# Attention softmax of a ViT layer: sign turned in the copy of the scores, maxima by a reduction, the mix scaled on GpSimd

**Profile.** One profiled execution on the slowest core, in us unless ns is written; L12 is line 12 of the kernel. 1 busy time (PEld: TensorE's weight loads), 2 busy tenths in 40 slices (PEclk: granted clock), 3 DMA queues, 4 the chain that ended last, 5 costly groups with the idle time before them and its releaser, 6 DMA issues.

```text
span 570.5 us, 10346 instructions; the slowest of 8 cores (562.7 to 570.5 us)
## 1 busy us (share of the span) xinstructions
PE 472.4 (83%) x2598; PEld 341.9 (60%) x2598; DVE 456.0 (80%) x2375; ACT 283.5 (50%) x910; POOL 175.6 (31%) x344
## 2 busy tenths in 40 slices
PE   5896777948968899889599999988699688678986
PEld 4575644637645446776478546756577456457865
DVE  5310645999996979899998699999988999899911
ACT  1045583526666335657575266565771454634301
POOL 2414332422464142215811143228411211321001
PEclk9588797987976699999879999999789899589998
DMA  5830123100101221111011311111011001210000
GB/s 200 258 129 17 17 39 76 30 12 15 20 1 22 36 65 22 25 29 20 11 19 23 92 21 19 27 20 21 8 30 39 16 15 19 45 16 2 19 10 9
DMA packets 26483, 21.61 MB, mean 38 GB/s; under 512 B 9588, under 2 KB 25140, under 8 KB 26432
## 3 DMA queue, kind: packets, MB, share of 16 engines
q1 hardware_dynamic: 22464, 15.75, 13.7%
q10 hardware_dynamic: 3968, 5.31, 2.9%
HBM read 10.83 MB, written 1.05 MB: 21 GB/s over the span
## 4 chain that ended last, share of the span: by engine, by line
PE 37%; DVE 37%; ACT 10%; issue 5%; POOL 5%; DMA 3%; SPq 1%; ACTq 0%; DVEq 0%; POOLq 0%
DVE work L1471 14%; DVE cut L1477 12%; PE pt_ps L792 5%; PE bank L880 3%; PE score_ps L777 3%; PE bank L824 3%; PE bank L1052 3%; DVE probs L1493 3%; PE bank L1003 3%; PE bank L956 2%; PE bank L844 2%; DMA by_row<-dots 2%; DVE work L1461 2%; PE bank L983 2%; DVE top L1437 2%
## 5 line engine op out<-in xcount | busy, mean ns | idle before, releaser
L1477 DVE MAX8 cut<-work 128x8 f32<-128x132 f32 (+20 forms) x588 | 171.4, 331 | 0.4
L1471 DVE MATCH_REPLACE8 work<-cut,work 128x244 f32<-128x244 f32 (+20 forms) x492 | 159.0, 330 | 0.0
L792 PE MATMUL pt_ps<-mix_n,probs 128*128 128x128 f32 (+16 forms) x400 | 72.7, 308 | 24.9 <-ACT mix_n L1163 24.7
L623 POOL TENSOR_TENSOR scores<-scores,future 128x8 f32<-128x8 f32 x128 | 23.8, 207 | 213.7 <-ACTq L1143 211.8
L792 PEld LDWEIGHTS pt_ps<-mix_n,probs 128*128 128x128 f32 (+16 forms) x400 | 48.7, 168 | 55.6 <-ACT mix_n L1163 37.5
L1437 DVE MAX8 top<-scores 128x8 f32<-128x44 f32 (+31 forms) x128 | 31.3, 286 | 56.0 <-POOL scores L623 48.9
L1163 ACT ACTIVATE mix_n<-post_mix,inv_total 128x128 f32<-128x128 f32 x128 | 44.4, 395 | 59.1 <-DVE inv_total L1503 51.2
L777 PE MATMUL score_ps<-by_row,pre_mix 128*128 128x232 f32 (+16 forms) x136 | 52.7, 480 | 12.3 <-POOL by_row L636 12.0
L1177 ACT COPY pt<-pt_ps 128x128 f32<-128x128 f32 (+14 forms) x196 | 40.8, 265 | 44.0 <-PE pt_ps L792 40.8
L636 POOL TENSOR_TENSOR by_row<-by_row,k_rows 128x448 f32<-128x448 f32 (+12 forms) x64 | 49.0, 766 | 34.9 <-DMA by_row<-dots 34.7
L880 PE MATMUL bank<-k_t,q_t 64*128 64x132 f32 (+1 forms) x256 | 44.5, 436 | 16.4 <-ACT wide L1333 9.7
(11 more groups left out here) (181 smaller groups left out, 809.6 us busy)
## 6 DMA issues: line engine op xcount, KB each, us to landing
x_in<-in_x_dram ACTq DMA_DIRECT2D x3, 768.0 KB, 5.5
w_sb<-in_L_ffn_w_dram SPq DMA_DIRECT2D x2, 1024.0 KB, 16.9
by_row<-dots SPq DMA_DIRECT2D x8, 130.0 KB
wq_sb<-in_L_attn_Wq_dram ACTq DMA_DIRECT2D x1, 1024.0 KB, 11.3
wk_sb<-in_L_attn_Wk_dram ACTq DMA_DIRECT2D x1, 1024.0 KB, 12.5
wv_sb<-in_L_attn_Wv_dram SPq DMA_DIRECT2D x1, 1024.0 KB, 6.7
wo_sb<-in_L_attn_Wo_dram SPq DMA_DIRECT2D x1, 1024.0 KB, 13.2
wg_sb<-in_L_attn_Wg_dram SPq DMA_DIRECT2D x1, 1024.0 KB, 14.4
```

Source lines behind the costliest of these rows:

```text
L792: last_mm = pe.matmul(pt_ps[k][0:j1 - j0, P * t:P * t + P], probs[:, s % 2, k, j0:j1], mix_n[:, s % 2, k, :], start=True, stop=True)
L1471: dve.match_replace(wrk[k], cut8[:, k, :], src[k] if r == 1 else wrk[k], TAKEN).then_inc(block_step[k], 1)
L1477: dve.max(cut8[:, k, :], wrk[k]).then_inc(block_step[k], 1)
```

**Old kernel.**

- time, median of 3 (lowest to highest): 575.58 us (575.49 to 581.43)
- the profiled execution's own time: 572.24 us
- its span, slowest core (all cores): 570.5 us (562.7 to 570.5)
- TensorE busy, VectorE busy: 472.4 us (83%), 456.0 us (80%)
- ScalarE busy, GpSimd busy: 283.5 us (50%), 175.6 us (31%)
- chain that ended last: TensorE 37%, VectorE 37%, ScalarE 10%, issue 5%, GpSimd 5%, DMA 3%
- VectorE in the 40 equal slices: 23 slices at 90% or more, 5 at 80 to 90%
- granted TensorE clock, mean of the slowest core: 0.895
- scaling of the mix on ScalarE (line 1163): 128 x 395 ns, 44.4 us
- copy of the scores on ScalarE (line 1136): 68 x 383 ns, 25.6 us

**Reference program.**

```python
edge = abs(conv(gray(x), scharr)).sum(1) / 2            # 256 x 256 an image
q, k, v = heads(layernorm(edge) @ (Wq, Wk, Wv))         # 16 heads of 64; 4 memory rows ahead of k and v
dots = 10 * l2norm(q) @ l2norm(k).T
dots = einsum('hg,bgij->bhij', W_pre_th, dots)          # heads mixed
dots = where(i < j - 4, -max, dots)                     # causal
vk = top_k(dots, 64)[0][..., -1:]
attn = softmax(where(dots < vk, -max, dots))
attn = einsum('hg,bgij->bhij', W_post_th, attn)         # heads mixed again
out = (attn @ v) * head_scale                           # then gate, Wo, residual, FFN
```

**Patch.** Four things change. ScalarE's copy of the scores multiplies by -1 for pairs in which a block has the "low" plan (VectorE turned the sign of each "low" block, in an instruction of its own). In pairs of "all" and "low" blocks VectorE finds the maximum by one `tensor_reduce` a block, which writes the negative maximum that the exponentials need; "top" pairs keep the eight largest and the small negation. GpSimd scales the mixing matrix by the inverse, at the end of its `core` step, in place of ScalarE. `cut8` gets two buffers.

```diff
+    def negated(p):
+        return any(plan(2 * p + k)[0] == "low" for k in range(2))
...
-        cut8 = sb("cut8", [P, 2, 8])
+        cut8 = sb("cut8", [P, 2, 2, 8])
...
-                    pool.tensor_tensor(own, own, future[:], ALU.add).then_inc(scores_ready, 1)
+                    pool.tensor_tensor(own, own, future[:], ALU.subtract if negated(order[s]) else ALU.add).then_inc(scores_ready, 1)
+
+            def normalise_mix(s):
+
+                pool.wait_ge(inv_ready, tally(inv_ready))
+                for k in range(2):
+                    pool.tensor_scalar(mix_n[:, s % 2, k, :], post_mix[:], inv_total[:, s % 2, k:k + 1], 1.0, ALU.mult, ALU.mult
+                                       ).then_inc(mix_ready, 1)
...
                 if s + AHEAD + 1 < NP or not last:
                     scale_rows(*later(s, AHEAD + 1, order))
+                normalise_mix(s)
...
-                    ins = act.copy(scores[:, s % 4, ks[0]:ks[-1] + 1, 0:n],
-                                   score_ps[r][:, at:at + len(ks) * n].rearrange("p (k n) -> p k n", n=n))
+                    ins = act.mul(scores[:, s % 4, ks[0]:ks[-1] + 1, 0:n],
+                                  score_ps[r][:, at:at + len(ks) * n].rearrange("p (k n) -> p k n", n=n),
+                                  -1.0 if negated(order[s]) else 1.0)
...
-                act.wait_ge(max_ready, tally(max_ready))
+                act.wait_ge(max_ready, tally(max_ready, 1 if plan(2 * order[s])[0] == "top" else 2))
...
-                                   bias=neg_max[:, s % 2, k:k + 1], scale=-1.0 if kind == "low" else 1.0,
+                                   bias=neg_max[:, s % 2, k:k + 1], scale=-1.0 if negated(order[s]) else 1.0,
...
-            def normalise_mix(s, order):
-
-                act.wait_ge(inv_ready, tally(inv_ready))
-                for k in range(2):
-                    act.mul(mix_n[:, s % 2, k, :], post_mix[:], inv_total[:, s % 2, k:k + 1]).then_inc(mix_ready, 1)
...
                 if step == "softmax":
-                    normalise_mix(at["slot"], at["order"])
                     if at["more"]:
                         exponentials(*later(at["slot"], 1, at["order"]))
...
             def find_max(s, order):
+                plans, src, _ = views(s, order)
 
                 dve.wait_ge(scores_ready, tally(scores_ready, 2))
-                for k, src in enumerate(views(s, order)[1]):
-                    dve.max(top8[:, s % 2, k, :], src).then_inc(max_step[k], 1)
+                for k in range(2):
+                    if plans[k][0] == "top":
+                        dve.max(top8[:, s % 2, k, :], src[k]).then_inc(max_step[k], 1)
+                    elif negated(order[s]):
+                        dve.tensor_reduce(neg_max[:, s % 2, k:k + 1], src[k], AXIS.X, ALU.min).then_inc(max_ready, 1)
+                    else:
+                        dve.tensor_reduce(neg_max[:, s % 2, k:k + 1], src[k], AXIS.X, ALU.max, negate=True).then_inc(max_ready, 1)
 
 
             def give_max(s, order):
-                plans, src, _ = views(s, order)
-                for k in range(2):
-
-                    dve.wait_ge(max_step[k], tally(max_step[k]))
-                    if plans[k][0] == "low":
-
-                        dve.tensor_scalar(src[k], src[k], -1.0, None, ALU.mult).then_inc(max_step[k], 1)
-                for k in range(2):
-                    if plans[k][0] == "low":
+                if views(s, order)[0][0][0] == "top":
+                    for k in range(2):
 
                         dve.wait_ge(max_step[k], tally(max_step[k]))
-                dve.tensor_scalar(neg_max[:, s % 2, :], top8[:, s % 2, :, 0], -1.0, None, ALU.mult).then_inc(max_ready, 1)
+                    dve.tensor_scalar(neg_max[:, s % 2, :], top8[:, s % 2, :, 0], -1.0, None, ALU.mult).then_inc(max_ready, 1)
```

More of the change, by code:

```diff
@@ L8 @@
 ACT = mybir.ActivationFunctionType
+AXIS = mybir.AxisListType
 P = 128
@@ L1458, in start_cut @@
                     if plans[k][0] == "low":
-                        dve.max(cut8[:, k, :], src[k]).then_inc(block_step[k], 1)
+                        dve.max(cut8[:, s % 2, k, :], src[k]).then_inc(block_step[k], 1)
                     elif plans[k][0] == "top":
@@ L1470, in find_cut @@
                             dve.wait_ge(block_step[k], tally(block_step[k]))
-                            dve.match_replace(wrk[k], cut8[:, k, :], src[k] if r == 1 else wrk[k], TAKEN
+                            dve.match_replace(wrk[k], cut8[:, s % 2, k, :], src[k] if r == 1 else wrk[k], TAKEN
                                               ).then_inc(block_step[k], 1)
@@ L1476, in find_cut @@
                             dve.wait_ge(block_step[k], tally(block_step[k]))
-                            dve.max(cut8[:, k, :], wrk[k]).then_inc(block_step[k], 1)
+                            dve.max(cut8[:, s % 2, k, :], wrk[k]).then_inc(block_step[k], 1)
             def cut_and_sum(s, order):
@@ L1492, in cut_and_sum @@
                     pr = probs[:, s % 2, k, 0:n]
-                    dve.scalar_tensor_tensor(out=pr, in0=scores[:, s % 4, k, 0:n], scalar=cut8[:, k, at:at + 1], in1=pr,
+                    dve.scalar_tensor_tensor(out=pr, in0=scores[:, s % 4, k, 0:n], scalar=cut8[:, s % 2, k, at:at + 1], in1=pr,
                                              op0=ALU.is_ge if kind == "top" else ALU.is_le, op1=ALU.mult,
```

**Estimate beforehand.** The prediction took VectorE to bound a bit over half of the span. It summed 575.6 - 4.5 (VectorE) - 1.5 (quicker mix) + 1 (mix behind rows) to 570.5 us, between 562 and 578.

**Effect.** The kernel now needs 0.9% more time.

The changed kernel takes 582.99 us (median of 11 runs, 579.99 to 585.58) against 577.27 us for the kernel before, measured beside it (median of 11 runs, 574.11 to 581.43): a ratio of 1.009, with a 95% interval of 1.0051 to 1.0129. It is slower by about 5 us; the forecast was 5 us faster.

The account below looks back on a forecast made before the run.

Parts of the forecast that it names:

- Less work for VectorE: VectorE without sign turns and small negations: at most about 8 us free, 4 to 5 us on the path.
- Its own overlap: On VectorE, each removed sign turn or small negation overlaps its neighbours by about 0.08 us.
- A quicker mix on GpSimd: Scaling on GpSimd at 0.299 us, not ScalarE's 0.395: products 0.15 us earlier at 23 waits, 1.5 us gained.
- The mix behind the rows: GpSimd takes the mix after scaling a later pair's rows, 15 transfer waits, 34.7 us; counted as 1 us lost.
- strongest way to slower: At the 15 waits mix and products delay the next scores, 27 us; half reaching VectorE gives about 584 us.

**Why the prediction was wrong.**

The forecast was 570.5 us, between 562 and 578, faster than the kernel before; measured were 583.0 us, 1.009 times the 577.3 us of before. The main cause of the loss is the place of the mix in GpSimd's program: it stood behind the mask and the scaling of later pairs' rows, and in some slots behind their transfer. With the mix between the mask and the rows, and not an instruction more or less, the kernel takes 0.992 times the time of the one before (0.984 to 0.9998), 570.5 us. At one granted clock (0.895 to 0.905) cores take 566.6 us on average with the kernel before, 570.2 us with the changed one and 563.3 us with the mix between mask and rows. (The sum on record gives 570.6 us, not 570.5; that changes nothing.)

**Less work for VectorE: the size was right, its worth depended on the rest.** The prediction counted at most 8 us less work, by taking a reduction to be as dear as a search for eight; VectorE's busy time fell from 456.0 to 447.5 us, and the 56 reductions take 9.3 us where the searches took 9.5 us. (Its own overlap, 0.08 us on each of the 56 instructions that go, would have left only 6.1 of 10.6 us.) (The Trainium skill, "VectorE: DVE Perf Modes", section "Rules for kernel authors", calls this reduction the slowest operation of the engine. Here it is as fast as the search for eight, 251 against 257 ns at 108 columns.) The prediction counted 4.5 us of this on the path. With the mix left on ScalarE the stretch from VectorE's first inverse of a pair's sums to its last is 4.1 us shorter than before on cores at a like clock (475.3 against 479.4 us), and at one clock its cores take 563.4 us against 566.6 us, 3.2 us less; the ratio of that kernel, 0.997 (0.984 to 1.010), can't tell it from none. With the mix late on GpSimd it is worth next to nothing: at one clock 570.2 us with VectorE's work reduced and 571.0 us with the mix alone moved.

**A quicker mix on GpSimd: wrong.** The prediction took 0.299 us for a scaling, from a product of the same 128x128 size with constants, and let pairs be ready 0.15 us earlier. With a factor for each partition, read from memory, it takes 0.374 us, 0.72 us a pair, as much as ScalarE's 0.69 us. TensorE was to wait for the mix 1 to 2 us less than 24.7 us; it waits 49.4 us. Even well placed the move to GpSimd wins nothing: at one clock cores take 563.3 us with the mix between mask and rows and 563.4 us with it left on ScalarE. (The Trainium skill, "GPSIMD Engine Reference", section "When to use GPSIMD", puts GpSimd at roughly line rate for operations with one input. The trace agrees that the operation isn't dear: 0.374 us against 0.395 us on ScalarE. The price lies elsewhere.)

**The mix behind the rows: the step that failed.** The prediction named this as its strongest way to slower, 584 us, and yet priced it at 1 us, since TensorE mostly has other products to do. Too often it had none: its wait for the mix doubled from 24.7 to 49.4 us, and at one clock the mix behind the rows costs about 7 us against the mix between mask and rows (570.2 and 563.3 us). That the 583.0 us measured lie so near to those 584 us is in part luck: that sum let 15 transfers delay the scores, but only at the end of the first image is time clearly lost where they are waited for, another 3.3 us came from behind the last inverse, and the kernel before itself ran at 577.3 us in place of 575.6 us. Three things were missed.

First, more than the transfers stands ahead of the mix. In every slot GpSimd first waits for ScalarE's copy of the scores two slots on, masks them and scales the rows three slots on. With ScalarE the mix was scaled right behind that copy; in the changed kernel the median slot has its mix 2.2 us after the later of copy and inverse, before 0.9 us (counted from the timelines of both, slowest core).

Second, this delay comes back on itself: the products of a pair stand ahead of the next scores on TensorE, the scores' copy stands ahead of the next mask, and the mask ahead of the next mix. In the middle of an image, from VectorE's inverse of slot 1 to that of slot 13, the delay eats up what VectorE saved: the median core takes 80.1, 82.6 and 79.7 us in the second to fourth image, 81.7, 81.6 and 79.5 us before, and 78.3, 80.5 and 77.7 us with the mix between mask and rows (at a higher clock, which is part of it). At the end of the first image, where GpSimd waits for the transfers of the next image's rows, more is lost: from the inverse of slot 13 to that of slot 17, the second of the next image, the changed kernel takes 41.3 to 44.0 us on its eight cores, before 38.1 to 39.8 us, and in 8 us of it VectorE was busy 4.79 us where it had been busy all the time. With the mix ahead of the rows in slots 4, 13, 14 and 15 alone, the slots whose transfers are waited for, this stretch takes 36.3 us on the core compared; with the mix ahead of them in all the other slots, 41.9 us. So it is these slots that cost the stretch; the wait for the transfer and the scaling of the rows, which both stand ahead of the mix there, were not taken apart. The executions of these two kernels, 575.4 and 587.9 us, point the same way, but are single ones. At the ends of the second and third image, with transfers waited for as well, the median core loses nothing or little (38.5 us against 38.0, 33.0 against 34.0). Why the first is different was not tested; there alone GpSimd also scales the output weights, 4.5 us right behind the mix of slot 13.

Third, what stands behind the mix on GpSimd waits for the inverse too. Near the end GpSimd's normalisation for the feed-forward part stood behind a mix that waited 4.72 us; ScalarE waited for it, TensorE idled 5.69 us in place of 1.30 us, and 16 products took 6.58 us in place of 3.69 us. From the last inverse to the end the eight cores of the changed kernel took 33.5 to 33.8 us, those of the kernel before 30.3 to 31.9 us; with only this normalisation put ahead of that mix, 30.4 to 32.0 us. This 3.3 us was in no term of the sum.

On core 7 the account closes: 568.6 against 564.5 us are 4.1 us, of which 3.3 us fall behind the last inverse, 1.3 us between the inverses (a gain of VectorE's turned into a loss) and -0.5 us before the first. Core 7 is the fastest core of the changed kernel between the inverses, 480.7 us where the others took 481.4 to 488.3 us, most at lower clocks; the kernel before took 478.2 to 480.2 us. The difference of all runs is about 5 us. What stays open: why the time is no better with the mix first of all in GpSimd's step (profiled at 573.2 us), where TensorE waits only 14.2 us for it. There the mask and the rows stand behind the inverse, and the trace shows TensorE waiting 24.9 us for rows instead, but no run took that apart. At one clock its cores take 564.1 us, near the 563.3 us of the other order.

**The clock.** The cores of the changed kernel were granted 0.866 to 0.888 of full speed, those of the kernel before 0.892 to 0.909, and TensorE was busy 483.7 us in place of 472.4 us with the same 2598 products. So part of the loss shows as slower products and not as waits. It goes with the waits: with the mix ahead of the rows the cores were granted 0.895 to 0.914. Near the end, 16 products took 3.69 us at a granted clock of 1.00 where TensorE had idled 1.30 us, and 6.58 us at 0.56, part of them at the lower of the clock's two levels, where it had idled 5.69 us. (The Trainium skill, "TensorE: Matmul & The Clock Gate", section "What's actually happening", says that the clock is set by how busy TensorE has been of late. These two stretches agree.)

**What to carry to other kernels.**

When an operation moves to a less busy engine, look at what stands ahead of it and behind it in that engine's program, before its duration: here 0.72 us a pair on one engine and 0.69 us on the other, and a difference of 1.7% between two places in the same program. Put what releases the next engine ahead of what waits for a transfer, and ask of every background step behind it whether it can bear that wait. The total of a wait says little: the parts that count are those where the engine that sets the pace has run out of work. And ask what the move can win at best: here the mix took as long on either engine, and its best place on GpSimd was worth no more than leaving it on ScalarE.

**What the runs showed of the hardware that was not expected.**

A scaling of 128x128 on GpSimd takes 374 ns with a factor for each partition and 299 ns with constants (lines of the kernel after; in the same execution a product with constants took 299 ns from a source of 16 columns read over and over, and 301 ns, once, from a plain one of 128 columns):

```profile
L619 POOL TENSOR_SCALAR x_in<-root_k 128x128 f32<-128x128 f32 x8 | 2.4, 299 | 0.7
L588 POOL TENSOR_SCALAR pre_mix<-pre_mix 128x128 f32<-128x128 f32 x1 | 0.3, 301 | 0.1
```

On VectorE a reduction to one maximum costs as much as the search for the eight largest, at all of the lengths met here (12 to 116 columns): 56 of either took 9.3 and 9.5 us.
